# Two load queues instead of one, and a new order of first loads, sums and bias, in a two-layer graph kernel

### What does this kernel compute?

```python
def reference(x, adj, weight, bias):                 # x 2048x512, adj 2048x2048, weight 512x512, all float32
    h = relu(layernorm(x))
    x = x + (adj @ (h @ weight) + bias)              # layer 1
    h = relu(layernorm(x))
    s = (adj + adj.T) * 0.5 + eye(2048)
    dinv = where(s.sum(1) > 0, s.sum(1) ** -0.5, 0)
    return x + (1e-8 * adj) @ (dinv[:, None] * s * dinv[None, :]) @ h     # layer 2
```

### What does the change do?

SyncE's queue keeps x, the groups, weight, bias and the late loads; the halves of the row tiles go to POOL's queue, with waits of their own. The first loads come in another order, x2 and x3 as single tiles. VectorE adds row tile 0 in the head instead of behind block 0, spreads the bias of block 0 and the sums of tiles 1 to 4 in another order over block 1, and takes part of x1 earlier in blocks 2 and 3. ScalarE centers tile 2 before it splits group 1. POOL adds the bias of block 3 right behind that of block 2.

```diff
         first_in = [sem(f"first_in{k}") for k in range(GK)]
         x_in = [sem(f"x_in{i}") for i in range(len(HEAD))]
+        x3_in = sem("x3_in")
...
 
-            def load_sum(t, h):
-                sp.dma_start(sum_half(t, h), sum_half(t, h, adj[t, h, :, :])).then_inc(sum_in[SYM_BUFS[t][h]], 16)
-            def load_tr(t, h):
-                j = half_index(t, h)
-                view, of, _ = tr_slot(j)
-                if TRS <= j < 2 * NT - 1:
-                    sp.wait_ge(sym_added, j - TRS + 1)
-                sp.dma_start(view, adj_t_rows[t, h, :, :]).then_inc(of, 16)
...
+            def load_x_tile(t, landed):
+                sp.dma_start(xb[:, t, :], x_tiles[t, :, :]).then_inc(landed, 16)
+            def load_first(k):
+                cols = slice(k * BW, (k + 1) * BW)
+                sp.dma_start(a_raw[:, 0, cols], adj_t[0, 0, :, cols]).then_inc(first_in[k], 16)
+            load_x_tile(0, x_in[0])
+            load_x_tile(1, x_in[1])
+            load_first(0)
+            load_x_tile(2, x_in[2])
+            load_x_tile(3, x3_in)
+            load_first(1)
+            load_group(1)
             for i, (c0, c1) in enumerate(HEAD):
-                if c1 - c0 == 1:
-                    cols = slice(i * BW, (i + 1) * BW)
-                    sp.dma_start(xb[:, c0, :], x_tiles[c0, :, :]).then_inc(x_in[i], 16)
-                    sp.dma_start(a_raw[:, 0, cols], adj_t[0, 0, :, cols]).then_inc(first_in[i], 16)
-                else:
-                    sp.dma_start(xb[:, c0:c1, :], x_pairs[c0 // 2, :, :, :]).then_inc(x_in[i], 16)
-                    load_group(i - 1)
+                if i < 3:
+                    continue
+                sp.dma_start(xb[:, c0:c1, :], x_pairs[c0 // 2, :, :, :]).then_inc(x_in[i], 16)
+                load_group(i - 1)
...
-            sp.wait_ge(h_lo_ready, NT)
-            load_sum(2, 0)
...
+            for s in range(NG, STEPS1):
+                load_group(s)
             n = NG * (NB - 1)
-            sp.wait_ge(stats_taken, 3 * BT)
-            load_sym(14)
-            for i in (4, 5, 6, 7):
-                load_group(n + i)
-            sp.wait_ge(z_added, 9)
-            load_sym(13)
-            sp.wait_ge(z_added, 10)
-            load_sum(15, 0)
-            load_tr(15, 0)
-            load_sum(15, 1)
-            load_tr(15, 1)
+            sp.wait_ge(*step_done(n + 2))
             load_late(0)
...
-                pool.wait_ge(a_lo_ready, NG * b + 5)
...
+            def add_bias(b):
                 for t in range(BT * b, BT * (b + 1)):
                     nc.gpsimd.tensor_tensor(xb[:, t, :], xb[:, t, :], bias_sb[:, :], ALU.add)\
                       .then_inc(pool_biased, 1)
+            pool.wait_ge(x_in[-1], 16)
+            load_sym(0)
+            load_sum(1, 0)
+            load_tr(1, 0)
+            load_sum(1, 1)
+            load_tr(1, 1)
+            pool.wait_ge(h_lo_ready, split_count(NT - 1))
+            load_sum(2, 0)
+            load_tr(2, 0)
+            load_sum(2, 1)
+            pool.wait_ge(w_lo_ready, ND)
+            load_sum(3, 0)
+            load_sum(3, 1)
+            load_tr(2, 1)
+            load_tr(3, 0)
+            pool.wait_ge(h_lo_ready, NT)
+            load_sum(4, 0)
+            load_tr(3, 1)
+            load_tr(4, 0)
+            pool.wait_ge(stats_taken, BT)
+            load_sum(4, 1)
+            load_tr(4, 1)
+            pool.wait_ge(bias_in, 16)
+            for b in (1, 2):
+                t = BT * b
+                for u in (1, 2):
+                    pool.wait_ge(z_added, t - 4 + u)
+                    load_sym(t + u)
+                add_bias(b)
+                if b == 2:
+                    add_bias(NB - 1)
+                for u in (3, 4):
+                    pool.wait_ge(z_added, t - 4 + u)
+                    load_sym(t + u)
+            pool.wait_ge(stats_taken, 3 * BT)
+            load_sym(14)
+            pool.wait_ge(z_added, 9)
+            load_sym(13)
+            pool.wait_ge(z_added, 10)
+            load_sym(15)
...
             root_head(2)
+            center(2, 2)
             split_a(1)
-            for t in (2, 3):
-                center(2, t)
-                split_h(2, t)
+            split_h(2, 2)
+            center(2, 3)
+            split_h(2, 3)
             split_a(2)
...
-            def end_rstd(i, between=None):
...
                 n = noted(nc.vector.reciprocal(r, rt[:, 1, c0:c1]))
                 if between:
                     dve.wait_ge(x_in[i + 1], 16)
-                    bn_stats(between[0])
+                    bn = bn_stats(between[0])
                 dve.wait_ge(chain, n)
                 n = noted(nc.vector.scalar_tensor_tensor(a, r, -0.5, r, ALU.mult, ALU.mult))
-                if between:
+                if between and between[1] > between[0] + 1:
                     bn = bn_stats(between[0] + 1)
+                if fill:
+                    fill()
                 dve.wait_ge(chain, n)
...
+            loops_added = {}
+            def add_loops(t):
+                on, i = t // BT // 2, t % (2 * BT)
+                diagonal = sum_half(t, on)
+                if SYM_BUFS[t][on] < SUMS:
+                    diagonal = diagonal[:, i * P:(i + 1) * P]
+                else:
+                    diagonal = diagonal[:, i // 2, (i % 2) * P:(i % 2 + 1) * P]
+                dve.wait_ge(sum_in[SYM_BUFS[t][on]], 16 * SYM_FILLS[t, on])
+                loops_added[t] = noted(nc.vector.scalar_tensor_tensor(diagonal, identity[:, :], 2.0, diagonal,
+                                                                      ALU.mult, ALU.add))
+            def add_half(t, h):
+                if h == t // BT // 2:
+                    dve.wait_ge(chain, loops_added[t])
+                else:
+                    dve.wait_ge(sum_in[SYM_BUFS[t][h]], 16 * SYM_FILLS[t, h])
+                view, of, fills = tr_slot(half_index(t, h))
+                dve.wait_ge(of, 16 * fills)
+                both = sum_half(t, h)
+                nc.vector.scalar_tensor_tensor(both, both, 1.0, sum_half(t, h, view),
+                                               ALU.mult, ALU.add, accum_out=rowsum[:, t, h:h + 1])\
+                  .then_inc(sym_added, 1)
+            def add_sym(t):
+                add_loops(t)
+                add_half(t, 0)
+                add_half(t, 1)
...
             dve.wait_ge(x_in[0], 16)
             end_stats(0, bn_stats(0))
-            end_rstd(0)
-            dve.wait_ge(x_in[1], 16)
-            end_stats(1, bn_stats(1))
+            end_stats(1, end_rstd(0, HEAD[1]))
             end_rstd(1)
             dve.wait_ge(x_in[2], 16)
             bn_stats(2)
+            dve.wait_ge(x3_in, 16)
             end_stats(2, bn_stats(3))
             end_rstd(2)
             split_a(1)
...
             for i in range(3, len(HEAD)):
-                c0, c1 = HEAD[i]
-                after = HEAD[i + 1] if i + 1 < len(HEAD) else None
-                bn = end_rstd(i, after)
-                if after:
-                    end_stats(i + 1, bn)
+                if i < len(HEAD) - 1:
+                    end_stats(i + 1, end_rstd(i, HEAD[i + 1]))
+                else:
+                    dve.wait_ge(identity_made, 2)
+                    end_rstd(i, fill=lambda: add_loops(0))
+                    add_half(0, 0)
                 split_a(i - 1)
-                for t in range(c0, c1):
+                for t in range(*HEAD[i]):
                     split_h(t)
                 if i >= len(HEAD) - ND:
                     split_w(i - len(HEAD) + ND)
+            add_half(0, 1)
...
             biased = {}
+            def add_bias(t):
+                biased[t] = noted(nc.vector.tensor_tensor(xb[:, t, :], xb[:, t, :], bias_sb[:, :], ALU.add))
             dve.wait_ge(bias_in, 16)
-            dve.wait_ge(identity_made, 2)
-            add_sym(0)
             for b in range(1, NB):
                 n, t = NG * b, BT * b
-                if b > 1:
+                if b == 1:
+                    split_t(0, 0)
+                    split_t(0, 1)
+                    add_bias(0)
+                    split_t(0, 2)
+                    add_bias(1)
+                    split_t(0, 3)
+                    add_sym(1)
                     split_a(n)
-                for c in range(ND):
-                    split_t(b - 1, c)
-                if b == 1:
-                    for r in range(BT):
-                        biased[r] = noted(nc.vector.tensor_tensor(xb[:, r, :], xb[:, r, :], bias_sb[:, :], ALU.add))
-                    split_a(n)
+                    add_bias(2)
                     take_x1(0)
                     split_a(n + 1)
                     take_x1(1)
-                    add_sym(1)
-                    add_sym(2)
-                    split_a(n + 2)
+                    add_loops(2)
+                    add_half(2, 0)
+                    add_bias(3)
                     take_x1(2)
                     aggregated = take_x1(3)
```

(69 more changed lines are left out.)

### What does the profiler show before the change?

One profiled execution on the slowest core, in us unless ns is written; L12 is line 12 of the kernel. 1 busy time (PEld: TensorE's weight loads), 2 busy tenths in 40 slices (PEclk: granted clock), 3 DMA queues, 4 the chain that ended last, 5 costly groups with the idle time before them and its releaser, 6 DMA issues.

```text
span 297.1 us, 4342 instructions; the slowest of 8 cores (292.5 to 297.1 us)
## 1 busy us (share of the span) xinstructions
PE 286.6 (96%) x1400; PEld 209.3 (70%) x1400; DVE 164.2 (55%) x358; ACT 74.0 (25%) x112; POOL 15.8 (5%) x18
## 2 busy tenths in 40 slices
PE   7979999999988999999999999999999999999995
PEld 7357888888863885888758678888588887353464
DVE  3599997896676154778311736877415746410100
ACT  3487875501111112301111205011111220100101
POOL 0000000000000600000004200000005000000000
DMA  6999999916992799880449598518899999990001
GB/s 128 290 264 285 309 315 312 331 67 174 344 291 113 257 336 333 286 338 10 141 111 316 220 360 285 195 44 244 299 341 315 341 320 328 341 317 14 20 18 38
DMA packets 23142, 69.76 MB, mean 235 GB/s; under 512 B 2256, under 2 KB 5456, under 8 KB 23120
## 3 DMA queue, kind: packets, MB, share of 16 engines
q1 hardware_dynamic: 23120, 69.48, 72.4%
HBM read 68.94 MB, written 0.52 MB: 234 GB/s over the span
## 4 chain that ended last, share of the span: by engine, by line
PE 78%; DMA 10%; DVE 5%; issue 3%; SPq 1%; ACT 1%; DVEq 0%; ACTq 0%
PE acc L357 20%; PE acc L358 20%; PE acc L359 20%; PE acc L469 9%; PE acc L413 8%; DMA tr_raw<-adj_t_rows 8%; DMA xb<-x 3%; PE acc L444 1%; DVE a_lo L634 1%; DVE stats L638 1%; DVE xb L808 1%; DVE h_lo L676 1%; DVE sum_raw L758 0%; DVE stats L734 0%; DVE xb L731 0%
## 5 line engine op out<-in xcount | busy, mean ns | idle before, releaser
L357 PE MATMUL acc<-a_hi,h_hi 128*128 128x512 f32 x248 | 97.3, 392 | 5.2 <-DVE a_lo L634 2.8
L358 PE MATMUL acc<-a_lo,h_hi 128*128 128x512 f32 x248 | 96.5, 389 | 0.0
L359 PE MATMUL acc<-a_hi,h_lo 128*128 128x512 f32 x248 | 96.5, 389 | 0.0
L357 PEld LDWEIGHTS acc<-a_hi,h_hi 128*128 128x128 f32 x248 | 46.5, 188 | 20.4 <-issue 10.9
L359 PEld LDWEIGHTS acc<-a_hi,h_lo 128*128 128x128 f32 x248 | 46.5, 188 | 9.8
L358 PEld LDWEIGHTS acc<-a_lo,h_hi 128*128 128x128 f32 x248 | 46.6, 188 | 9.3
L634 DVE TENSOR_TENSOR a_lo<-a_raw,a_hi 128x1024 fp32r<-128x1024 f32 x27 | 33.9, 1255 | 33.7 <-ACT a_hi L513 33.5
L513 ACT CAST a_hi<-a_raw 128x1024 fp32r<-128x1024 f32 x27 | 28.2, 1047 | 87.2 <-PE acc L359 72.9
L758 DVE SCALAR_TENSOR_TENSOR sum_raw<-sum_raw,tr_raw 128x1024 f32<-128x1024 f32 x27 | 32.5, 1222 | 15.1 <-DMA tr_raw<-adj_t_rows 14.4
L413 PE MATMUL acc<-sum_raw,xb 128*64 128x512 f32 x108 | 27.4, 597 | 0.0
L351 POOL TENSOR_TENSOR xb<-xb,bias_sb 128x512 f32<-128x512 f32 x12 | 15.1, 1290 | 210.4 <-DVE a_lo L634 210.4
(11 more groups left out here) (76 smaller groups left out, 195.0 us busy)
## 6 DMA issues: line engine op xcount, KB each, us to landing
tr_raw<-adj_t_rows SPq DMA_DIRECT2D x31, 512.0 KB, 8.9
a_raw<-adj_t SPq DMA_DIRECT2D x27, 512.0 KB, 8.1
sum_raw<-adj SPq DMA_DIRECT2D x27, 512.0 KB, 8.4
late<-adj_t SPq DMA_DIRECT2D x26, 512.0 KB, 11.8
xb<-x SPq DMA_DIRECT2D x7, 512.0 KB, 8.5
xb<-adj SPq DMA_DIRECT2D x5, 512.0 KB, 10.1
tr_raw<-adj_t SPq DMA_DIRECT2D x3, 512.0 KB, 8.2
sum_raw<-weight SPq DMA_DIRECT2D x4, 256.0 KB, 6.7
```

What stands on the lines that cost most here:

```text
L357: nc.tensor.matmul(dst, wh, mh, start=first, stop=False)
L358: nc.tensor.matmul(dst, wh, ml, start=False, stop=False)
L359: return nc.tensor.matmul(dst, wl, mh, start=False, stop=last)
```

### What were the times without the change?

| | |
|---|---|
| time, median of 3 runs | 296.83 us (296.18 to 296.92) |
| the profiled execution's own time | 298.73 us |
| its span on the slowest core, of 8 (292.5 to 297.1 us) | 297.1 us |
| TensorE busy | 286.6 us, 96% |
| weight loads, VectorE, ScalarE, POOL busy | 209.3, 164.2, 74.0, 15.8 us |
| DMA | 69.76 MB, mean 235 GB/s |
| mean granted TensorE clock, per core | 0.999 to 1.000 of full speed |

### What happened to the run time?

Run time went up by 1.2%.

The changed kernel takes 300.12 us (median of 4 runs, 299.9 to 302.42) against 296.5 us for the kernel before beside it: ratio 1.0121, 95% interval 1.0078 to 1.0164. The profiled execution took 300.09 us; its cores span 294.1 to 298.5 us, at a granted clock of 0.999 to 1.000 of full speed.

A forecast was written before the change was run, and what follows sets the result against it. TensorE was taken to bound the kernel, busy 286.6 of 297.1 us, so only gaps could be won: 0.8 + 2.4 = 3.2 us, from 296.8 to 293.6 us, 8 times in 10 within 291.4 to 297.4 us.

The forecast's parts named there:

- The step that failed: From 98 to 150 and 200 to 252 us TensorE never idles, so the moved bias and decoupled groups win nothing.
- The other side: Slower, chance 0.17: eight bias adds ahead of tiles 11 and 12, VectorE held 5 us by one late tile, about 299 us.
- The head, 0.8 us: After the first step's plain matmuls TensorE waits 2.13 us for h's first low half; 0.8 us of it gained.
- the half microsecond later: TensorE's first step begins perhaps half a microsecond later, from a 0.7 us statistics pass inside tile 0's chain.
- The second gap, 2.4 us: At 80 to 98 us TensorE waits 2.8 us for A's low half; loads starting sooner bring 2.4 us back.

### Why was the prediction wrong?

- **The main cause of the slowdown.** Taking the row tiles out of SyncE's queue took away their place ahead of the groups and late loads. The two queues then shared the DMA engines just where the transfers fill the time (93 to 97% from 200 to 252 us). Row tiles 14 and 15 landed late, VectorE, working in order, waited up to 8.03 us for a half, and TensorE got gaps of about 1 us at 218 and at 240 us on four of eight cores. With the loads of tiles 14, 13 and 15 alone put back ahead in SyncE's queue the kernel took 297.99 us where the kernel before took 297.31 us, ratio 1.0018, against 1.0121 for the whole change. With the late loads alone held until tile 15 had landed, its last half took 9.3 us instead of 18.1 and the gap at 240 us went: the ratio was 1.0034.
- **The second cause.** The eight bias adds in one run held a VectorE split of 1.23 us for 9.28 us and cost every core 1.58 us of TensorE. With the run cut to four adds alone, that gap went on every core, but the late tiles still cost the slower cores up to 3.9 us, and the time (299.81 us, ratio 1.0106, interval 1.0051 to 1.016) was not clear of the whole change's. With the three tiles back in SyncE's queue as well, it was 296.27 us, ratio 0.9973, 1.72 us less than with the tiles alone.
- **The step that failed.** The prediction saw that TensorE never idled from 98 to 150 and from 200 to 252 us, and took that the moved bias and the groups freed from the row tiles' waits could *win* nothing there. In its sum both stood at nothing; they cost 1.58 us on every core and about 2 us more on four of them. The eight adds in a run stood at 165 us, between these two stretches, where it did not look. It should have asked what they could *lose*. A stretch without gaps is no proof of slack: the row of 97% DMA said that the order of loads mattered there, and two queues give that order up.
- **The other side was named, with the wrong mechanism.** About 299 us was given if POOL's bias adds held up the loads of tiles 11 and 12 and one late tile held VectorE for 5 us. One late tile did hold it, for 6.8 to 8.0 us on four cores, but it was tile 14, late by sharing; tiles 11 and 12 were added without a wait. The adds did harm by holding VectorE itself. The trace of the kernel before already had the sign: twice on each core a split that met POOL's adds took 2.04 to 2.06 us, where the others took 1.23.
- **The head, 0.8 us.** That much was counted as gained of the wait for the low half of h. TensorE's first step with three matmuls began at 16.54 us on the mean of eight cores before and at 15.94 us after: 0.6 us gained. The wait for the low half of h shrank from 1.2 us on that mean (2.13 us on the slowest core) to 0.3 us. The first plain matmul began at 8.56 instead of 8.08 us, the half microsecond later that was forecast, but not for the reason given, a statistics pass in the chain of tile 0: on seven of eight cores its last wait was for adjacency columns that now stand behind x (1.52 us on core 2). Nearly right in size, and one of its two reasons was not.
- **The second gap, 2.4 us.** That much was counted as gained of 2.8 us in which TensorE waits for the low half of A. It went: from 76 to 98 us neither TensorE nor VectorE waits for loads. But 2.8 us was the worst core of an execution that took 298.73 us, 1.9 us above the median. On the eight cores TensorE waited 1.1, 1.6, 1.7, 0.2, 1.3, 0.9, 0 and 2.8 us for the low half of A, 1.2 us on the mean. And 0.4 to 0.8 us came back on four cores at 56 us, where VectorE now waits for tile 0's second half (1.30 us on core 2) before it finishes h. Both gains together are near 1.5 us, not 3.2: on the mean of eight cores the same matmul starts at 94.34 us instead of 95.86. TensorE is 1.7 us ahead of the kernel before at 172 us, level after the gap at 174 us, and 1.1 us behind at 252 us. The kernel with both repairs, which keeps the new head and POOL's queue for all but three tiles, ended about 1.0 us below the kernel before (297.31 - 296.27), an interval that just reaches no difference.
- **Left open.** Tile 14's lateness was undone only by moving its loads, not by holding the groups beside it. The head's parts were not run apart. When the bias run alone was cut, one core waited 3.1 us at 239 us, where no core of the changed kernel waited more than 1.34; why is not shown.

### What carries over to other kernels?

Where transfers fill the time, one in-order queue is also a priority list: before loads are split over two queues, look which load each stretch needs first, and hold the others back. Elementwise work on POOL is not free for VectorE: keep its runs short and in stretches where VectorE idles. Read a gap's size from all cores, and ask of a stretch without gaps how far it is from one.

### What did the runs show of the hardware that was not expected?

- A VectorE instruction with two SBUF inputs was held through a whole run of POOL adds: 9.28 us for eight, 4.3 us for four that it met early, 2.04 us for the end of four, each time ending about 1.1 us after the last add. POOL's own adds did not slow (1.28 us). Whether a hold costs time depends on the slack: four adds at 103 us held one VectorE instruction 4.25 to 4.99 us on each core, and TensorE did not wait.
- Half of the cores were slower, and not always the same. In the changed kernel's profiled execution cores 0, 2, 5 and 7 spanned 296.9 to 298.5 us and the others 294.1 to 294.7; in another execution it was 1, 2, 5 and 6, in the run with the bias put back 1, 3, 5 and 7: one of each pair (0,1), (2,3), (4,5), (6,7), at the same granted clock (0.999 to 1.000). In both profiles the slower ones are those whose tiles landed late. The kernel before has such a distance too: 2.25 us within a pair on the median of its 22 executions, 3.65 with the whole change and 0.95 with both repairs. What the pair shares was not tested.
